# An MoE kernel's last stage with gathers, base loads and first terms tile by tile, and the row numbers made one stage earlier

## The edit

The two operations of the shared network's activation move: the square from VectorE to ScalarE, the low part from GpSimd to VectorE. The first term `g0*w0` moves from VectorE to ScalarE, except in LATE. The row numbers of all 32 tiles are computed by five operations of VectorE at the end of the expert stage (`mine` holds 1024 elements per partition) in place of six small ones for each chunk. Gathers, base loads and stores go tile by tile through rings of eight tiles; the four gate vectors are loaded once. LATE comes sixth in the order, and its second product has four PSUM buffers in place of two.

```diff
@@ -1529,7 +1529,7 @@

-    f32, f32r, i32 = mybir.dt.float32, mybir.dt.float32r, mybir.dt.int32
+    f32, f32r, i32, u32 = mybir.dt.float32, mybir.dt.float32r, mybir.dt.int32, mybir.dt.uint32
     ALU, ACT, AX = mybir.AluOpType, mybir.ActivationFunctionType, mybir.AxisListType
     ctx = ExitStack()
     with ctx:
@@ -1548,6 +1548,8 @@
         a = sb("a_e", [P, 2, EI])
         ahi, alo = sb("ahi_e", [P, 2, EC, P], f32r), sb("alo_e", [P, 2, EC, P], f32r)
         y = sb("y_e", [P, XR, D])
+        mine, moved = sb("mine", [P, 2, NTILE, E]), sb("moved", [P, 2, NTILE])
+        moving = sem("moving")
         txb = [pb(f"tx{i}", [P, KC, P]) for i in range(2)]
         ub = [pb(f"ue{i}", [P, 512]) for i in range(2)]
         tab = [pb(f"ta{i}", [P, 512]) for i in range(2)]
@@ -1679,6 +1681,18 @@
                                             ahi[:, z, :, :].bitcast(f32), ALU.subtract).then_inc(alo_ready, 1)

             rounds(dve, round_)
+
+            bx = lambda v: v.unsqueeze(1).unsqueeze(1).broadcast_to([P, 2, NTILE, E])
+            nc.vector.tensor_tensor(mine[:, :, :, :], K.choice[:, :, :].unsqueeze(3).broadcast_to([P, 2, NTILE, E]),
+                                    bx(K.order_e[:, :]), ALU.is_equal).then_inc(moving, 1)
+            dve.wait_ge(moving, 1)
+            nc.vector.tensor_tensor(mine[:, :, :, :], mine[:, :, :, :], bx(K.shift[:, :]), ALU.mult).then_inc(moving, 1)
+            dve.wait_ge(moving, 2)
+            nc.vector.tensor_reduce(moved[:, :, :], mine[:, :, :, :], AX.X, ALU.add).then_inc(moving, 1)
+            dve.wait_ge(moving, 3)
+            nc.vector.tensor_tensor(moved[:, :, :], K.slots[:, :, :], moved[:, :, :], ALU.subtract).then_inc(moving, 1)
+            dve.wait_ge(moving, 4)
+            nc.vector.tensor_copy(K.slots[:, :, :].bitcast(u32), moved[:, :, :])

         @block.tensor
         def _(pe):
@@ -1740,154 +1754,141 @@
 def combine_phase(nc, K):

...
-    ALU, ACT, AX = mybir.AluOpType, mybir.ActivationFunctionType, mybir.AxisListType
-    ORDER = (0, 1, 2, LATE, 3, 4, 5, 6)
-    AT = ORDER.index(LATE)
+    ALU, ACT = mybir.AluOpType, mybir.ActivationFunctionType
+    ORDER = (0, 1, 2, 3, 4, LATE, 5, 6)
+    AT = ORDER.index(LATE) * TPC
+    DEEP = 2 * TPC
     ctx = ExitStack()
     with ctx:
         sb = lambda n, s, d=f32: ctx.enter_context(nc.sbuf_tensor(n, s, d))
...
-        gb = sb("gb_f", [P, 2, D])
-        base = sb("base_f", [P, 2, TPC, D])
-        g = sb("g_f", [P, 2, TPC, 2, D])
-        z = sb("z_f", [P, 2, TPC, D])
-        idx = sb("idx_f", [P, 2, 2, TPC], u32)
-        w = sb("w_f", [P, 2, 2, TPC])
-        mine = sb("mine", [P, 2, TPC, E])
-        moved = sb("moved", [P, 2, TPC])
-        relu, sq = sb("relu_f", [P, 2, CH]), sb("sq_f", [P, 2, CH])
+        gb = sb("gb_f", [P, NB, D])
+        base = sb("base_f", [P, DEEP, D])
+        g = sb("g_f", [P, DEEP, 2, D])
+        z = sb("z_f", [P, DEEP, D])
+        relu, sq = sb("relu_f", [P, 2, CH]), sb("sq_f", [P, 4, CH])
         ahi, alo = sb("ahi_f", [P, FC, CH], f32r), sb("alo_f", [P, FC, CH], f32r)
         upb = [pb(f"upf{i}", [P, CH]) for i in range(2)]
-        dnb = [pb(f"dnf{i}", [P, D]) for i in range(2)]
+        dnb = [pb(f"dnf{i}", [P, D]) for i in range(TPC)]
         gb_in = [sem(f"gb_in{i}") for i in range(2)]
         out_sent = [sem(f"out_sent{i}") for i in range(2)]
         base_in = [sem(f"base_in{i}") for i in range(2)]
-        g_in = [[sem(f"g_in{i}_{j}") for j in range(TPC)] for i in range(2)]
...
         block = ctx.enter_context(nc.Block())

+        def tile_of(n):
+
+            return ORDER[n // TPC] * TPC + n % TPC
+
+        def late(n):
+
+            return ORDER[n // TPC] == LATE
+
+        def scaled_by_act(n):
+
+            return n if n < AT else n - TPC
+
         @block.sync
         def _(sp):
-            def load(k):
-                c, par = ORDER[k], k % 2
-                if k >= 2:
-                    sp.wait_ge(z_ready, (k - 1) * TPC)
-                sp.dma_start(gb[:, par, :], K.modd[c // 2:c // 2 + 1, GB, :].broadcast_to([P, D])).then_inc(gb_in[par], 16)
-                rows = K.x1d if c == LATE else K.part
-                sp.dma_start(base[:, par, :, :], rows[c * CH:(c + 1) * CH, :].rearrange("(j p) d -> p j d", p=P)).then_inc(base_in[par], 16)
-
-            load(0)
-            load(1)
-            for k, c in enumerate(ORDER):
-                for j in range(TPC):
-                    sp.wait_ge(z_ready, k * TPC + j + 1)
-                    sp.dma_start(K.out[c * CH + j * P:c * CH + (j + 1) * P, :], z[:, k % 2, j, :]).then_inc(out_sent[k % 2], 16)
-                if k + 2 < NCH:
-                    load(k + 2)
+            def load(n):
+                rows, t = K.x1d if late(n) else K.part, tile_of(n)
+                sp.dma_start(base[:, n % DEEP, :], rows[t * P:(t + 1) * P, :]).then_inc(base_in[n // TPC % 2], 16)
+
+            def gates(b):
+                sp.dma_start(gb[:, b, :], K.modd[b:b + 1, GB, :].broadcast_to([P, D])).then_inc(gb_in[min(b, 1)], 16)
+
+            gates(0)
+            for n in range(TPC):
+                load(n)
+            gates(1)
+            for n in range(TPC, DEEP):
+                load(n)
+            gates(2)
+            gates(3)
+            for n in range(NTILE):
+                t = tile_of(n)
+                sp.wait_ge(z_ready, n + 1)
+                sp.dma_start(K.out[t * P:(t + 1) * P, :], z[:, n % DEEP, :]).then_inc(out_sent[n // TPC % 2], 16)
+                if n + DEEP < NTILE:
+                    load(n + DEEP)
             for par in range(2):
-                sp.wait_ge(out_sent[par], NCH // 2 * TPC * 16)
+                sp.wait_ge(out_sent[par], NTILE // 2 * 16)

         @block.gpsimd
         def _(pool):
-            def gather(k, n):
-                j, c = n // 2, n % 2
-                nc.gpsimd.indirect_dma_start(out=g[:, k % 2, j, c, :], out_offset=None, in_=K.ys,
-                                             in_offset=bass.IndirectOffsetOnAxis(ap=idx[:, k % 2, c, j:j + 1], axis=0))\
-                    .then_inc(g_in[k % 2][j], 16)
-
-            def low(m):
-                pool.wait_ge(ahi_ready, m + 1)
-                nc.gpsimd.tensor_tensor(alo[:, m, :], sq[:, m % 2, :], ahi[:, m, :].bitcast(f32), ALU.subtract).then_inc(alo_ready, 1)
-
-            for k in range(NCH):
-                pool.wait_ge(idx_ready, k + 1)
-                apart(pool)
-                if k == 1:
-                    for m in range(FC):
-                        low(m)
-                        if m < TPC:
-                            gather(k, 2 * m)
-                            gather(k, 2 * m + 1)
-                else:
-                    for n in range(2 * TPC):
-                        gather(k, n)
+            for n in range(NTILE):
+                if n >= DEEP:
+                    pool.wait_ge(both_done, n - DEEP + 1)
+                t = tile_of(n)
+                for c in range(2):
+                    nc.gpsimd.indirect_dma_start(out=g[:, n % DEEP, c, :], out_offset=None, in_=K.ys,
+                                                 in_offset=bass.IndirectOffsetOnAxis(ap=K.slots[:, c, t:t + 1].bitcast(u32), axis=0))\
+                        .then_inc(g_in[n % DEEP], 16)

         @block.scalar
         def _(act):
-            for m in range(FC + 1):
-                if m < FC:
-                    act.wait_ge(up_done, m + 1)
-                    if m >= 2:
-                        act.wait_ge(sq_ready, m - 1)
-                    nc.scalar.activation(relu[:, m % 2, :], upb[m % 2][:, :], ACT.Relu).then_inc(relu_ready, 1)
-                if m >= 1:
-                    act.wait_ge(sq_ready, m)
-                    nc.scalar.activation(ahi[:, m - 1, :], sq[:, (m - 1) % 2, :], ACT.Copy).then_inc(ahi_ready, 1)
+            def first_term(n):
+                if n >= DEEP:
+                    act.wait_ge(out_sent[n // TPC % 2], n // DEEP * (TPC * 16))
+                act.wait_ge(g_in[n % DEEP], n // DEEP * 32 + 32)
+                t = tile_of(n)
+                nc.scalar.activation(z[:, n % DEEP, :], g[:, n % DEEP, 0, :], ACT.Identity, scale=K.wts[:, 0, t:t + 1]).then_inc(weighted, 1)
+
+            for m in range(FC):
+                act.wait_ge(up_done, m + 1)
+                if m >= 2:
+                    act.wait_ge(sq_ready, m - 1)
+                nc.scalar.activation(relu[:, m % 2, :], upb[m % 2][:, :], ACT.Relu).then_inc(relu_ready, 1)
+                act.wait_ge(relu_ready, m + 1)
+                if m >= 4:
+                    act.wait_ge(alo_ready, m - 3)
+                nc.scalar.activation(sq[:, m % 4, :], relu[:, m % 2, :], ACT.Square).then_inc(sq_ready, 1)
+                act.wait_ge(sq_ready, m + 1)
+                nc.scalar.activation(ahi[:, m, :], sq[:, m % 4, :], ACT.Copy).then_inc(ahi_ready, 1)
+                if m >= 2:
+                    first_term(m - 2)
+            for n in range(FC - 2, NTILE):
+                if not late(n):
```

(88 more changed lines are left out.)

## What the kernel has to compute

```python
x = x + ga * attention(h, ...)
h = layernorm(x) * (1 + cb) + sb
routed = sum over the 2 chosen experts e of w_e * (relu(h @ w_up[e])**2 @ w_down[e])
shared = relu(h @ shared_up)**2 @ shared_down
x = x + gb * (routed + shared)
```

## Baseline

| what | us |
|---|---|
| device time, median of 3 | 2197.07 |
| the profiled execution's own device time | 2196.82 |
| its span | 2195.1 |
| last operation of VectorE in the expert stage starts (it takes 0.42) | 2054.31 |
| last stage: SyncE issues its first DMA | 2059.81 |
| TensorE's first group of 12 products of the last stage: start, length | 2059.87, 5.47 |
| GpSimd starts to issue the first gather | 2062.15 |
| VectorE starts its last operation (0.69) | 2191.82 |

### Its profile

The page is one execution under the profiler, slowest core; times in us unless marked ns, Lnnn a source line. Parts: engine busy times, 40 slices in busy tenths (PEclk is TensorE's granted clock), DMA queues, the critical chain, the costliest instruction groups (busy, mean ns, idle before and its releaser), DMA issues. The chain is left out here.

```text
span 2195.1 us, 34827 instructions
## 1 busy us (share of the span) xinstructions
PE 1887.2 (86%) x9947; PEld 1197.3 (55%) x9948; DVE 1278.2 (58%) x3104; ACT 821.7 (37%) x1372; POOL 685.0 (31%) x770
## 2 busy tenths in 40 slices
PE   4799989999898999889999994999999859999850
PEld 0555544655434655435645432777777648888740
DVE  3356666356566356665466626555556746655578
ACT  1335555145453255453255532222222124555300
POOL 0101115001125011133011242544445679510364
PEclk8789999899999899999899996999999979999975
DMA  6312231222212222403122214222221478644577
GB/s 207 82 30 55 48 101 59 69 58 59 68 50 69 58 59 59 116 1 110 30 58 59 63 58 178 91 92 91 91 91 58 153 247 263 207 150 153 179 263 271
DMA packets 107274, 230.66 MB, mean 105 GB/s; under 512 B 23384, under 2 KB 23384, under 8 KB 107116
## 3 DMA queue, kind: packets, MB, share of 16 engines
q1 hardware_dynamic: 82160, 167.94, 25.7%
q0 software_dynamic: 14848, 50.34, 6.8%
q10 hardware_dynamic: 10112, 10.51, 1.6%
HBM read 112.28 MB, written 66.12 MB: 81 GB/s over the span
## 5 line engine op out<-in xcount | busy, mean ns | idle before, releaser
L401 ACT ACTIVATE pr<-sc 128x1024 f32<-128x1024 f32 (+3 forms) x384 | 308.1, 811 | 264.6 <-PE sc L670 244.5
L325 POOL TENSOR_SCALAR_AFFINE_SELECT pr<-pr 128x256 f32<-128x256 f32 x256 | 105.7, 413 | 952.9 <-ACT pr L401 952.7
L690 PE MATMUL O<-pr,V 128*32 128x512 f32 (+3 forms) x3072 | 328.3, 501 | 14.5 <-ACT oD L413 14.5
L514 DVE TENSOR_REDUCE mx<-ring 128x1 f32<-128x512 f32 x256 | 169.7, 679 | 240.6 <-PE ring L645 239.0
L510 DVE CUSTOM_DVE_ANT_0 ring<-ring,mask 128x512 f32<-128x512 f32 (+3 forms) x512 | 240.9, 512 | 66.8 <-PE ring L645 64.7
L670 PE MATMUL sc<-stk 128*128 128x512 f32 (+3 forms) x768 | 244.6, 400 | 15.2 <-ACT pr L401 13.1
L670 PEld LDWEIGHTS sc<-stk 128*128 128x128 f32 x768 | 116.9, 191 | 255.4 <-ACT pr L401 154.6
L645 PE MATMUL ring<-stk 96*128 96x512 f32 (+3 forms) x768 | 216.3, 381 | 10.2 <-DVE mx L510 4.3
L645 PEld LDWEIGHTS ring<-stk 96*128 96x128 f32 x768 | 144.1, 202 | 57.1 <-DVE mx L510 18.9
L636 PE MATMUL ring<-hhi,whi 128*128 128x512 f32 x256 | 112.4, 439 | 27.1 <-DVE hlo L489 15.2
L539 DVE RECIPROCAL oD<-oD 128x128 f32<-128x128 f32 x128 | 117.7, 935 | 28.4 <-ACT oD L413 28.4
(11 more groups left out here) (278 smaller groups left out, 3844.1 us busy)
## 6 DMA issues: line engine op xcount, KB each, us to landing
stk<-st SPq DMA_DIRECT2D x384, 128.0 KB, 2.4
x_e<-xs SPq DMA_DIRECT2D x79, 256.0 KB, 2.7
ys<-y_e SPq DMA_DIRECT2D x79, 256.0 KB, 2.1
xt<-in_L_attn_x_dram ACTq DMA_DIRECT2D x16, 512.0 KB, 6.4
st<-in_L_attn_x_dram SPq DMA_DIRECT2D x32, 256.0 KB, 2.7
x1d<-pr SPq DMA_DIRECT2D x32, 256.0 KB, 2.0
raw_e<-in_L_ffn_w_up_dram POOLq DMA_DIRECT2D x16, 512.0 KB, 5.1
raw_e<-in_L_ffn_w_down_dram POOLq DMA_DIRECT2D x16, 512.0 KB, 6.2
```

Source lines behind the costliest of these rows:

```text
L325: nc.gpsimd.affine_select(out=t, in_=t, compare_op=ALU.is_ge, fill=0.0, base=0, pattern=[[0, 2], [1, P]], channel_multiplier=-1).then_inc( ...
L401: nc.scalar.activation(pr[:, g % PRB, :, off:], sc[g % 2][:, :, off:], ACT.Exp, scale=SCALE).then_inc(exp_done, 1)
L514: nc.vector.tensor_reduce(mx[:, heads[0]:heads[-1] + 1, qt, part], bank[:, 0:len(heads) * w].rearrange("p (e k) -> p e k", e=len(heads)), ...
L690: last = nc.tensor.matmul(O[row:row + 32, off:], V[:, col:col + DH], pr[:, g % PRB, e, off:], start=(i == 0), stop=(i == 4 * c + 3))
```

## On the chip

The edit saved 1.6% of the run time.

| | before | after |
|---|---|---|
| device time, median, us | 2197.41 | 2161.08 (2159.30 to 2165.06) |
| ratio of the two, 95% interval | | 0.9839 (0.9825 to 0.9853) |
| profiled execution: device time, span, us | 2196.82, 2195.1 | 2159.30, 2157.5 |
| last stage: SyncE's first DMA to the end of the span, us | 2059.81 to 2195.1: 135.3 | 2056.58 to 2157.5: 100.9 |

The change saves 36 us. In the profiled executions 34.4 of 37.6 us lie in the last stage; the other 3.2 us are an earlier start of that stage. The code ahead of it differs only by the five operations that make the row numbers. In both profiles 2.6 us pass from the end of ScalarE's last copy of the expert stage to SyncE's first DMA of the last stage, so these cost nothing there; and in all the profiles here the stage starts anywhere between 2056.6 and 2063.3 us.

A forecast was written before the change was run, and what follows sets the result against it. DMA engines were to bound the last stage: 34.6 MB at 340 GB/s, 102 us from about 2060.5 to 2162.5, plus 3 us for the end, span 2165.5, plus 1.7 gives 2167 us. Range 2157 to 2180.

The forecast's parts named there:

- no resource is full throughout: Last stage, kernel before: nothing is full throughout its 135 us; transfers took 76% of the 16 DMA engines over 141 us.
- the rest is order: Last stage, kernel before: gathers wait for row numbers and base loads for a whole chunk; 13.8 us on a base load.
- 13.8 us of a base load: Chain of waits, kernel before: 13.8 us on a base load, quoted to show that base loads wait for a whole chunk.
- Three operations of VectorE for a tile: Last stage after: 0.75 + 0.69 + 0.69 us, 2.2 with gaps; 71 us over 32 tiles, about 80 with low parts and LATE.
- TensorE done before the sixth chunk: Last stage after: TensorE should be done with both products before the sixth chunk is reached, around 2115 us.
- The DMA engines become the limit: Last stage after: transfers set the length, 34.6 MB at 340 GB/s, 102 us from about 2060.5 to 2162.5.
- The size of the transfer term: Last stage after: 34.6 MB at 340 GB/s take 102 us, from about 2060.5 to 2162.5.
- The 340: Last stage, kernel before: DMA rate of about 340 GB/s, from 36.4 MB in 107 us, reused for the changed kernel.
- the 3 us for the end: End of the last stage: the last tile, computed and stored after its gather, leaves DMA engines partly idle, adding about 3 us.
- The 34.6 MB: Last stage after: bytes the DMA engines carry, 1 MB less of gate vectors, with 0.5 MB of last `ys` stores.
- The row numbers fit behind the last product of the expert stage: Expert stage: about 4 us of VectorE fit behind last down product and store, removing 2 us ahead of the first gather.
- The rival: Last stage: unbroken gathers slow VectorE's two last operations to about 1.58 us, 134 us from 2068, kernel 2206; slower had chance 0.04.

## Afterwards

### Why the prediction was right in its outcome, and which step of it failed

The kernel became 36 us faster (2197.41 to 2161.08); 2167 was forecast, with 2157 to 2180 as range. The main cause is that VectorE had too much work in the last stage: before, it was busy for 106.1 of 135.3 us, and its stream of operations, with its waits, set the length of the stage. After, 74.5 us of work are left; GpSimd's unbroken row of gathers and, close behind it, the full DMA engines set the length, at 100.9 us. The 34.4 us between the two can be walked in three steps, each a kernel that was run:

| kernel | last stage us | step | device time us | step |
|---|---|---|---|---|
| after | 100.9 | | 2161.08 | |
| after, with row numbers, first terms and squares back on VectorE in the last stage | 119.7 | 18.8 | 2183.17 | 22.1 |
| before, with the low parts on VectorE | 126.4 | 6.7 | 2187.01 | 3.8 |
| before | 135.3 | 8.9 | 2197.41 | 10.4 |

The first step, the largest, is VectorE's work alone: VectorE is busy for 101.2 us there and waits for nothing after its first rows. The last step is the low parts on GpSimd; put back alone into the changed kernel they cost 11.5 us. They hurt twice: gathers wait behind them in GpSimd's queue, and a VectorE operation beside one of them takes about twice as long. The middle step is the order of the chunks, the transfers by tile, the four product buffers, the gate vectors and a copy of the weights (1.3 us of VectorE), taken together. After its first tile VectorE waits 9.0 us for TensorE and for a base load in the kernel with 126.4 us, and not at all in the one with 119.7.

Point by point:

- The prediction said of the kernel before that no resource is full throughout and that, beside VectorE's slow operations, the rest is order (gathers waiting for row numbers, base loads for a whole chunk). This was the step that failed. VectorE was never summed up for the kernel before; its row in the stage, 106.1 us busy beside 14.9 us of waits after its first tile, would have named it. Order and transfers by tile are worth 3.8 to 6.7 us of 36 together, and singly they carry little: in the changed kernel the late chunk at its old place left the stage at 100.4 us, and buffers released by the chunk at 100.9, against 100.9; in the kernel before, the late chunk in sixth place gave 3 us. Row numbers made late cost 4.4 us in the changed kernel, and these are work for VectorE as well. Of the 13.8 us of a base load that the prediction quoted, VectorE waited only 2.8; with the same 1 MB loads and a lighter VectorE it waited 1.5 us and the stage was not longer.
- The time did not rest on that step. It was added up from the limits of the changed kernel alone, so the wrong account of the kernel before cost the forecast nothing.
- Three operations of VectorE for a tile, 2.2 us with the gaps: held. They took 749 + 692 + 692 ns, and VectorE was busy for 74.5 us with the low parts. It started its first tile at 2067.65 (2068 was forecast) and ended the last at 2155.0 (2150), as it waited for rows on the way.
- TensorE done before the sixth chunk, by about 2115: it was, at 2102.0.
- The DMA engines become the limit: held in part. The chain of waits of the changed kernel runs through GpSimd's 64 gathers, which never wait for a buffer, and the prediction had no term for their 90.6 us. With half of the gathers replaced by plain loads of the same size GpSimd's busy time fell from 71 to 39 us and the stage only from 100.9 to 98.2; so the DMA engines come right behind.
- The size of the transfer term was off: 102 us plus 3 for the end were forecast at 340 GB/s, 105.7 from 2059.8 to 2165.5, and 100.9 were measured. The 340 were bytes over the busy time of the DMA engines. That quotient is not constant: in the stretch from 2070 to 2110 us of the changed kernel it is 382 (397 GB/s at a share of 1.04), and why is open. Against this the first 10 us and the last 17 us of the stage are slow (269 GB/s, then 282 and 143), which the 3 us for the end did not cover. The two errors mostly cancelled, and that is luck. The 34.6 MB were also said to hold the last `ys` stores; gathers, loads and stores of the last stage alone make 34.6, and the trace has 34.87 from 2055 us on.
- The Trainium skill, "DMA: Bandwidth & Descriptors", § Bandwidth, gives a core about 358 GB/s when both cores that share the memory are streaming, and says that its own measured figures, up to 425 GB/s for a transfer of 16 MB, are for one core alone. This kernel runs on one core, and its trace agrees: 397 GB/s over 40 us, with loads, gathers and stores mixed, is above the one and below the other.
- The row numbers fit behind the last product of the expert stage: held. From the end of ScalarE's last copy of that stage to SyncE's first DMA of the next there are 2.6 us before and after, and the first gather starts 0.8 us into the stage where it was 2.3.
- The rival, by which unbroken gathers slow VectorE to about 1.58 us an operation and the kernel to 2206: refuted. With GpSimd issuing gathers for 90 us without a stop, VectorE's operations kept their 692 and 749 ns in the mean. The slow ones of before came from GpSimd's arithmetic: with the low parts on VectorE in the kernel before, the gate multiplication fell from 913 to 692 ns in the mean of 32. The Trainium skill, "Trainium Architecture — The Big Picture", § What this means for kernel authors, has VectorE and GpSimd contend for a port pair that they share, under an exclusive lock, not by splitting its bandwidth. By that rule the traces agree: one operation of 691 ns waits out one of GpSimd's of 1.2 to 1.6 us, and one lasted 5.65 us beside four of them in a row.

What stays open: the 6.7 us of the middle step were not split among its parts, and each stage length is from one profile. The parts are not additive either. The changed kernel has about 8 us to spare for VectorE, and only what goes beyond them costs its length: 12.9 us of first terms put back on VectorE made the stage 4.2 us longer, and 26.8 us of first terms, row numbers and squares 18.8 us.

### What to carry to other kernels

Sum each engine's busy time over the stage, for the kernel before, before its waits are explained: an engine at 78% with a few short waits can be the bound even where the chain of waits shows data and other engines, because the others wait for what it makes (here row numbers) and for the buffers that it frees. Undo parts together as well as singly; here the single undos gave about nothing twice, then 4.2, 4.4 and 11.5 us, and three on VectorE together gave 18.8. And compare the length of the stage, not only the whole: a part that changed nothing looked 4 us slower, since the stages ahead of it ended up to 6.7 us earlier or later from one profile to the next.

### What the runs showed of the hardware

- An indirect gather of 128 rows of 2 KB holds GpSimd for 0.95 to 1.5 us (1.0 in the mean of the first ten of the changed kernel, 1.116 in the mean of its 64, most of them issued while the DMA engines are full, 1.053 in the kernel before) and 0.30 us pass before the next.
- VectorE's elementwise operations with two tensors in SBUF rise from 0.69 to between 1.6 and 2.1 us (from 0.75 to 1.54 for the form with three operands) where one subtraction on GpSimd runs beside them, to 5.65 us beside four in a row, and not at all beside the issue of gathers.
- The 16 DMA engines moved 397 GB/s over 40 us of mixed gathers, loads and stores, and 402 over 10 us with half of the gathers as plain loads.
